# Graph attention plus graph layer on eight cores: the opening's q stack, first bias tiles, weight high parts and second q group rearranged

**Profiler page.** One profiled execution on the slowest core, in us unless ns is written; L12 is line 12 of the kernel. 1 busy time (PEld: TensorE's weight loads), 2 busy tenths in 40 slices (PEclk: granted clock), 3 DMA queues, 4 the chain that ended last, 5 costly groups with the idle time before them and its releaser, 6 DMA issues.

```text
span 344.4 us, 5649 instructions; the slowest of 8 cores (341.1 to 344.4 us)
## 1 busy us (share of the span) xinstructions
PE 312.1 (91%) x1940; PEld 249.6 (72%) x1940; DVE 243.9 (71%) x575; ACT 189.6 (55%) x392; POOL 127.4 (37%) x132
## 2 busy tenths in 40 slices
PE   1669999999999989999999999999899999999950
PEld 0458966765776656576689969998698987988840
DVE  2698667676868898776756973678654585598786
ACT  3578778875878888787651444127411273123431
POOL 1028339940003430035040448833241032543555
PEclk9969999999999999999999999999999999999985
DMA  6563664696332239000006400200000000000022
GB/s 137 184 183 77 162 176 98 162 259 143 86 87 50 58 80 301 34 2 2 3 3 216 141 0 2 69 2 1 0 2 0 0 3 0 0 2 1 2 91 91
DMA packets 18140, 25.02 MB, mean 73 GB/s; under 512 B 3392, under 2 KB 11072, under 8 KB 18112
## 3 DMA queue, kind: packets, MB, share of 16 engines
q1 hardware_dynamic: 18112, 24.66, 26.4%
HBM read 14.95 MB, written 1.57 MB: 48 GB/s over the span
## 4 chain that ended last, share of the span: by engine, by line
PE 61%; DVE 17%; ACT 6%; issue 5%; DMA 5%; SPq 4%; POOL 2%; POOLq 0%; DVEq 0%; ACTq 0%
PE bank L623 12%; PE bank L473 9%; PE bank L440 7%; PE bank L692 7%; PE bank L466 6%; PE bank L489 6%; PE bank L648 6%; PE bank L674 3%; PE bank L447 3%; DVE e_row L1105 3%; DMA q_stack<-q_lo_part 2%; SPq L353 2%; DMA x_raw<-in_xT 2%; ACT e_row L829 2%; DVE sm L999 2%
## 5 line engine op out<-in xcount | busy, mean ns | idle before, releaser
L999 DVE CUSTOM_DVE_ANT_0 sm<-bank,bias 128x512 f32<-128x512 f32 x96 | 65.2, 683 | 26.5 <-PE bank L466 25.8
L784 ACT ACTIVATE sm<-sm,least 128x512 f32<-128x512 f32 x96 | 69.4, 724 | 18.1 <-DVE least L999 17.6
L473 PE MATMUL bank<-ident,sm 128*128 128x128 f32 x384 | 57.7, 273 | 2.1 <-DVE pT L1008 1.5
L473 PEld LDWEIGHTS bank<-ident,sm 128*128 128x128 f32 x384 | 47.1, 140 | 13.3 <-issue 3.2
L466 PE MATMUL bank<-k_stack,q_stack 96*128 96x512 f32 x96 | 43.5, 453 | 5.1 <-DMA q_stack<-q_hi_part 5.1
L440 PE MATMUL bank<-xs,weights 128*128 128x512 f32 x108 | 35.7, 456 | 8.0 <-ACT xs L761 8.0
L792 ACT COPY pT<-bank 128x512 f32<-128x512 f32 x48 | 27.7, 578 | 13.3 <-PE bank L473 12.9
L466 PEld LDWEIGHTS bank<-k_stack,q_stack 96*128 96x128 f32 x96 | 18.5, 193 | 20.5 <-issue 12.5
L1008 DVE COPY pT<-bank 128x512 f32<-128x512 f32 x48 | 32.9, 685 | 0.0
L1401 POOL TENSOR_TENSOR e_part<-e_row,e_part 128x512 fp32r<-128x512 f32 x12 | 17.0, 1415 | 39.2 <-ACT e_part L834 39.2
L623 PE MATMUL bank<-xs,weights 128*128 128x512 f32 x108 | 30.0, 410 | 1.4 <-DVE m_left L1076 1.4
(11 more groups left out here) (143 smaller groups left out, 578.8 us busy)
## 6 DMA issues: line engine op xcount, KB each, us to landing
q_stack<-q_hi_part SPq DMA_DIRECT2D x48, 64.0 KB, 2.0
k_stack<-k_hi_part SPq DMA_DIRECT2D x40, 64.0 KB, 2.2
aT<-in_adjT SPq DMA_DIRECT2D x2, 1024.0 KB, 8.3
x_raw<-in_xT SPq DMA_DIRECT2D x6, 256.0 KB, 4.4
y<-in_x SPq DMA_DIRECT2D x2, 768.0 KB, 8.6
q_stack<-q_lo_part SPq DMA_DIRECT2D x20, 64.0 KB, 2.2
bias<-in_adj SPq DMA_DIRECT2D x2, 512.0 KB, 7.1
bias<-in_adj SPq DMA_DIRECT2D x1, 1024.0 KB, 7.1
```

What stands on the lines that cost most here:

```text
L473: last = nc.tensor.transpose(ps_t[T % 2][:, m * P:(m + 1) * P], sm[:, T % RING, m * P:(m + 1) * P], ident[:, :])
L784: nc.scalar.activation(tile, tile, ACT.Exp, bias=least[:, T % RING:T % RING + 1], scale=-1.0, accum_out=sums[G % 2][:, n, j:j + 1]).then_i ...
L999: nc.vector.tensor_tensor_reduce(out=sm[:, T % RING, :], in0=ps_s[T % 3][:, :], in1=bias[u][:, t // HG, :], scale=1.0, scalar=BIG, op0=ALU ...
```

**Timings so far.**

| | before |
|---|---|
| runs | 344.80, 347.11, 347.23 us; median 347.11 |
| profiled execution: its own time | 346.17 us |
| span of its slowest core, of all cores | 344.4 us, 341.1 to 344.4 us |
| PE (TensorE matmul) busy | 312.1 us, 91% |
| DVE (VectorE) busy | 243.9 us, 71% |
| ACT (ScalarE) busy | 189.6 us, 55% |
| POOL (GpSimd) busy | 127.4 us, 37% |
| chain that ended last | PE 61%, DVE 17%, ACT 6%, issue 5%, DMA 5%, SPq 4%, POOL 2% |

**Computes.**

```python
# x (16, 512, 384), adj (16, 512, 512), 12 heads of 32
q, k, v = split_heads(x @ Wq + bq), split_heads(x @ Wk + bk), split_heads(x @ Wv + bv)
s = einsum('bhqd,bhkd->bhqk', q, k) / sqrt(32) + beta * adj[:, None]
s = where(adj[:, None] > 0, s, -9e15)
x = layernorm(x + merge_heads(softmax(s) @ v))
h = x
for l in range(2):                                  # the second part of the kernel
    m_left, m_right = h @ W_left[l].T, h @ W_right[l].T
    u = tri_mix(h @ m_left.T, h @ m_right.T, adj) / sqrt(384)
    e = exp(u) * adj
    ctx = e / (e.sum(2) + 1e-10) @ (h @ W_lin[l].T + b_lin[l])
    h = relu(ln_a[l] * standardize(ctx) + ln_b[l])
out = layernorm(x + h)
```

**Change tried.**

- Of the 8 DMAs that move the two high copies of q in group 0, SyncE issues four (place 0) and GpSimd four (place 2), with a semaphore of their own. SyncE issues the second part of the Wk load behind its four, no longer ahead of them. The small loads of bq, bk and beta go from SyncE to ScalarE's queue.
- The high parts of the remaining columns of Wq and Wk and of all of Wv are made by GpSimd, behind its DMAs, and no longer by ScalarE.
- The first bias tiles are made in two VectorE operations each, no longer three, and the first of them after the copies into the stacks. The low part of the rest of Wq follows mask 0, and bias tile 1 follows mask 1 (before: mask 0).
- TensorE runs ten 128x128 matmuls of the identity at the start. Parts 0 and 1 of the second q group stand before the first score; its k group is one tile later.

```diff
-    PE_Q = {1: (0, 1, 2), 2: (10, 11, 12), 3: (at(1, 3), at(1, 8), at(1, 9))}
+    PE_Q = {1: (-2, -1, 2), 2: (10, 11, 12), 3: (at(1, 3), at(1, 8), at(1, 9))}
-    PE_K = {1: (2, 3, 4), 2: (11, 12, 13)} | {G: tuple(at(G - 2, t) for t in (8, 9, 10)) for G in (3, 4, 5)}
+    PE_K = {1: (3, 4, 5), 2: (11, 12, 13)} | {G: tuple(at(G - 2, t) for t in (8, 9, 10)) for G in (3, 4, 5)}
-    W_V = (1, 2)
+    W_V = 2
+    WARM = 10
...
# SyncE
-        for dst, src in ((bq_col, bq), (bk_col, bk)):
-            sp.dma_start(dst[:, :], src).then_inc(loads, 16)
-        sp.dma_start(beta_neg[:, :], beta.partition_broadcast(P)).then_inc(loads, 16)
         load_adj(0, slice(0, 2), adj_first)
         load_columns(stage1, Wq, slice(P, D), wq_staged[1])
+        sp.wait_ge(q_hi, 1)
+        for j in range(HG):
+            sp.dma_start(q_stack[0][0:HD, j, :].bitcast(F32),
+                         q_part[0][j * HD:(j + 1) * HD, :].bitcast(F32)).then_inc(q_stacked, 16)
         load_columns(wk_stage, Wk, slice(P, D), wk_staged[1])
-        sp.wait_ge(q_hi, 1)
-        for place in (0, 2):
-            for j in range(HG):
-                sp.dma_start(q_stack[0][place * HD:(place + 1) * HD, j, :].bitcast(F32),
-                             q_part[0][j * HD:(j + 1) * HD, :].bitcast(F32)).then_inc(q_stacked, 16)
         load_columns(wv_stage, Wv, slice(0, D), wv_staged)
...
# TensorE
                 if T == 0:
                     pe.wait_ge(q_stacked, stacked_upto(q_stacked, 0))
+                    pe.wait_ge(q_stacked_pool, HG * 16)
...
+        pe.wait_ge(ident_ready, 2)
+        for _ in range(WARM):
+            nc.tensor.matmul(ps_o[:, 0:P], ident[:, :], ident[:, :], start=True, stop=True)
         for w, hi, lo, to, done in ((w_q, wq_hi, wq_lo, ps_w[0], q_done), (w_k, wk_hi, wk_lo, ps_w[1], k_done)):
...
-        pe.wait_ge(ident_ready, 2)
+        part_of_q(1, 0)
+        part_of_q(1, 1)
         for T in range(TILES):
...
# ScalarE
+        for dst, src in ((bq_col, bq), (bk_col, bk)):
+            act.dma_start(dst[:, :], src).then_inc(loads, 16)
+        act.dma_start(beta_neg[:, :], beta.partition_broadcast(P)).then_inc(loads, 16)
         first_hi(w_q, stage1, slice(0, P), SCALE, wq_staged[0], wq_hi)
...
-        first_hi(w_q, stage1, slice(P, D), SCALE, wq_staged[1], wq_rest_hi)
...
-        first_hi(w_k, wk_stage, slice(P, D), 1.0, wk_staged[1], wk_rest_hi)
...
-            if T == W_V[0]:
-                first_hi(w_v, wv_stage, slice(0, D), 1.0, wv_staged, wv_hi)
...
# VectorE
-            nc.vector.tensor_scalar(bias[0][:, n, :], bias[0][:, n, :], beta_neg[:, 0:1], None,
-                                    ALU.mult).then_inc(step, 1)
-            dve.wait_ge(step, 3 * n + 2)
-            nc.vector.tensor_tensor(bias[0][:, n, :], bias[0][:, n, :], oT[:, :], ALU.add).then_inc(step, 1)
+            nc.vector.scalar_tensor_tensor(bias[0][:, n, :], bias[0][:, n, :], beta_neg[:, 0:1], oT[:, :], ALU.mult,
+                                           ALU.add).then_inc(step, 1)
...
-        first_bias(0)
         part_lo(0, ps_w[0], q_hi, bq_col, q_part, q_stacked, q_lo)
         place(q_part[1], q_lo, q_stack[0], 1)
         part_lo(0, ps_w[1], k_hi, bk_col, k_part, k_stacked, k_lo)
         place(k_part[0], k_hi, k_stack[0], 1)
-        first_lo(w_q, stage1, slice(P, D), SCALE, wq_rest_hi, wq_rest_lo)
+        first_bias(0)
         for T in range(TILES):
             G, t = divmod(T, SUBS)
             mask(T)
             if T == 0:
+                first_lo(w_q, stage1, slice(P, D), SCALE, wq_rest_hi, wq_rest_lo)
+            if T == 1:
                 first_bias(1)
-            if T == W_V[1]:
+            if T == W_V:
                 first_lo(w_v, wv_stage, slice(0, D), 1.0, wv_hi, wv_lo)
...
# GpSimd
+        def first_hi(w, stage, columns, scale, staged, hi):
+            pool.wait_ge(staged, 16)
+            nc.gpsimd.tensor_scalar(w[:, 0, :, columns], stage[:, :, columns], scale, None, ALU.mult).then_inc(hi, 1)
...
+        pool.wait_ge(q_hi, 1)
+        for j in range(HG):
+            pool.dma_start(q_stack[0][2 * HD:3 * HD, j, :].bitcast(F32),
+                           q_part[0][j * HD:(j + 1) * HD, :].bitcast(F32)).then_inc(q_stacked_pool, 16)
+        first_hi(w_q, stage1, slice(P, D), SCALE, wq_staged[1], wq_rest_hi)
+        first_hi(w_k, wk_stage, slice(P, D), 1.0, wk_staged[1], wk_rest_hi)
+        first_hi(w_v, wv_stage, slice(0, D), 1.0, wv_staged, wv_hi)
         pool.wait_ge(wk_rest_hi, 1)
```

More of the change, by code:

```diff
@@ L196, in build @@
     placed_act, placed_dve = sem("placed_act"), sem("placed_dve")
-    q_stacked, k_stacked = sem("q_stacked"), sem("k_stacked")
+    q_stacked, k_stacked, q_stacked_pool = sem("q_stacked"), sem("k_stacked"), sem("q_stacked_pool")
     s_done, masked, exp_done = sem("s_done"), sem("masked"), sem("exp_done")
@@ L261, in stacked_upto @@
         if stacked is q_stacked:
-            return G * STACK_DMAS + 2 * HG * 16
+            return G * STACK_DMAS + HG * 16
         return G * STACK_DMAS - (HG * 16 if G else 0)
@@ L768, in part_hi @@
                 act.wait_ge(placed_dve, 2 * HG)
+            if G == 1 and stacked is q_stacked:
+                act.wait_ge(q_stacked_pool, HG * 16)
             wait(act, stacked, stacked_upto(stacked, G - 1))
@@ L995, in mask @@
                 elif t // HG < 2:
-                    dve.wait_ge(first_bias_step, 3 * (t // HG + 1))
+                    dve.wait_ge(first_bias_step, 2 * (t // HG + 1))
                 else:
@@ L1054, in first_bias @@
                 dve.wait_ge(adj_first, 16)
-            wait(dve, step, 3 * n)
+            wait(dve, step, 2 * n)
             nc.vector.tensor_scalar(oT[:, :], bias[0][:, n, :], 0.0, NEG, ALU.is_le, ALU.mult).then_inc(step, 1)
-            dve.wait_ge(step, 3 * n + 1)
-            nc.vector.tensor_scalar(bias[0][:, n, :], bias[0][:, n, :], beta_neg[:, 0:1], None,
-                                    ALU.mult).then_inc(step, 1)
-            dve.wait_ge(step, 3 * n + 2)
-            nc.vector.tensor_tensor(bias[0][:, n, :], bias[0][:, n, :], oT[:, :], ALU.add).then_inc(step, 1)
+            dve.wait_ge(step, 2 * n + 1)
+            nc.vector.scalar_tensor_tensor(bias[0][:, n, :], bias[0][:, n, :], beta_neg[:, 0:1], oT[:, :], ALU.mult,
+                                           ALU.add).then_inc(step, 1)
         def feature_lo(k, c):
```

**Outcome.** New time over old: 1.0118, so slower.

The changed kernel takes 350.73 us (median of 6 runs, 348.96 to 351.82) against 346.94 us for the kernel before (median of 6 runs): a ratio of 1.0118, 95% interval 1.0074 to 1.0161. It is slower. One of the six runs of the kernel before, at 362.03 us, was disturbed; it is in that median and not in the ratio. The profiled execution took 348.96 us; its slowest core has a span of 347.1 us.

What follows compares the result with a forecast made beforehand. The opening was taken as bound by latency, then TensorE; 2.4 us less TensorE work, partly taken back by VectorE, left a gain of 1 to 2 us kept to the end: 345.6 us, range 342.6 to 348.4.

Steps and rivals of the forecast that it cites:

- the term for VectorE: VectorE waits in order for Wv before mask 3, at 28 us against 27.10, taking back part of TensorE's gain.
- The forecast of mask 3: GpSimd makes Wk's and Wv's high parts, 1.85 + 2.8 us from roughly 22 us; mask 3 follows at 28 us.
- The strongest way to a slower kernel: GpSimd's DMA issues and three whole-weight operations delay later work 4 to 5 us, starving TensorE: about 349.5 us; slower chance 0.12.
- The stack: Opening: half of eight transfer issues leave SyncE, so the q stack completes about 2.4 us earlier, near 18 us.
- the six matmuls in front of the first score: Second q group's matmuls fill TensorE's gap from 18.0 to 20.4 us; the first score starts where it did.
- A second term: With six matmuls moved ahead of the first score, the next scores have 2.4 us less TensorE work between them.
- The warming matmuls: Ten matmuls at TensorE's start, counted as nothing because a gap follows before the first projection.
- The gap named as the reason: TensorE's warming matmuls were to end some 2 us before the first projection, leaving a gap again.

**Why the prediction was wrong.**

**The outcome.** The kernel became slower by 1.18% (3.8 us in the medians). 345.6 us was forecast, 1.5 us below the 347.11 us known then. The main cause is the making of the weights' high parts on GpSimd: with them back on ScalarE the changed kernel took 347.45 us, no longer measurably slower than before (ratio 1.0029, interval 0.9993 to 1.0065), and put alone into the kernel before they made it 0.90% slower (0.48 to 1.31%).

**The step that failed is the size of the term for VectorE.** The prediction put mask 3 at 28 us (27.10 before on core 1, the slowest and the one that was read; the median of the cores is 26.77), and from that the seventh score near 29 us and a gain of 1 to 2 us. Mask 3 starts at 30.50 and the seventh score at 31.96 (before: 29.64), medians of the eight cores. The forecast of mask 3 was Wv's high part ready at 26.65 us (22 + 1.85 + 2.8) and its low part behind it. It went wrong in three pieces, again by medians. Wv's high part is ready at 27.35 us, mainly as the operation on 128x1152 takes 3.12 to 3.64 us on GpSimd and not 2.8. VectorE turns to Wv's low part at 27.97 us, since on half of the cores it was itself stuck in the bias tile. And the low part takes 2.68 us, not 1.35, as GpSimd is by then at Wk's low part.

**What was missing is that the two engines keep each other out.** The prediction counted only the wait for a result. A bias operation of 0.75 us took 3.30 us when GpSimd had begun its operation 0.13 us before it, and ended 0.31 us behind GpSimd's; when VectorE began 0.10 us earlier, it took its 0.75 us and GpSimd 3.64 instead of 3.13. A kernel in which ScalarE made the real high parts and GpSimd only did the same operations into a scratch tile lost 1.9 us by the ends of its cores against the one without them, with no result on VectorE's path to wait for. The Trainium skill, SBUF — State Buffer, section "Who interferes with whom", has this rule: VectorE and GpSimd share one pair of ports, and an operation of VectorE with two inputs in SBUF, or in a mode that uses both ports, and one of GpSimd that reads SBUF hold it for a whole instruction, whoever begins first. The traces agree on which operations collide: the masks, with one input in PSUM, took 0.67 to 0.69 us in all 471 cases that began beside GpSimd's work (10 to 45 us, all eight traces), and the expensive collisions above lasted to the end of GpSimd's operation. They don't agree with "a whole instruction" everywhere. On core 7 of the changed kernel the same bias operation began 1.64 us into GpSimd's work on Wk and took its 0.75 us, and GpSimd took 2.64 us instead of 2.14. There GpSimd was held up in the middle of its instruction; the measurement decides.

Even in the kernel before (core 1) the operation that multiplies a bias tile by beta took 1.93 us when it began 0.20 us behind GpSimd's subtraction for Wk, and 0.49 us without it. The trace showed that ahead of the change:

```profile
13.23 0.49 DVE L1058 TENSOR_SCALAR bias<-bias,beta_neg 128x512 f32<-128x512 f32 x1
...
21.84 1.85 POOL L1437 TENSOR_TENSOR weights<-att,weights 128x768 fp32r<-128x768 f32 x1 [19.17 <-ACT weights L838]
22.04 1.93 DVE L1058 TENSOR_SCALAR bias<-bias,beta_neg 128x512 f32<-128x512 f32 x1
```

**The strongest way to a slower kernel was named, and came true in part.** It blamed three operations on GpSimd that delay Wk's low part, the bias tiles and, through Wv, mask 3; mask 3 was indeed the place. It did not name that the engines hold each other up, which is more than half of the loss. One condition of it was wrong: issuing DMAs on GpSimd was not dear, 2.25 us for four, as on SyncE (2.50). It put the time at 349.5 us, and 350.73 was measured; that the two are close is partly luck.

**The stack came nearly as forecast, and the six matmuls in front of the first score too.** The prediction had the stack of q complete near 18 us and the six matmuls of the second q group end at 20.4, so that the first score starts where it did. The last transfer landed at 18.2 us (19.4 before) and the first score started at 20.46 (medians of the eight cores). On the core that was read it had stood at 20.16; the median before was 19.52, so the median core lost 0.9 us here. The prediction looked at no other wait of the first score, which also needs ScalarE's fifth copy of k into its stack. In the kernel before that copy ends at 18.69 us, so a shorter stack alone could gain 0.8 us at most. With the high parts on ScalarE and the rest of the change in place the copy ends at 19.67 and is what releases the first score, at 19.94 and 0.4 us later than before. The copy is late as x's last chunk was ready 0.5 us and k's first part 1.0 us later than before. What makes x's chunk late was not tried.

**A second term failed: the six matmuls moved forward were worth nothing behind mask 1.** They were to leave the next scores 2.4 us less TensorE work between them. With the high parts on ScalarE mask 1 came 1.69 us earlier, but mask 3 0.16 us later, the seventh score only 0.4 us earlier (29.22 us against 29.64), and the cores ended 0.3 us later. Between masks 0 and 3 VectorE has 6.5 us of work (masks, the low parts of the rest of Wq and of Wv, bias tile 1) and no idle time on most cores; in the kernel before it had 6.1 us there. Moving the low part of Wq's rest behind mask 0 put 0.95 us more into just this stretch, and the fused bias operation did not offset it. That this order is what took the gain is read from the traces; no kernel with the old order was run.

**The warming matmuls were rightly counted as nothing.** Taking them out left the time where it was (1.0018 against 1.0029, both with the high parts on ScalarE). The gap named as the reason lies a little later than forecast: they end at 5.6 to 6.2 us, at the first projection matmul, and the next one starts 2.3 to 3.5 us behind that one.

What stays open: the 0.3 us that the rest of the change costs in the traces lies inside its interval. With the high parts on ScalarE the changed kernel is still 0.3 us ahead at mask 32 and 0.4 us behind at mask 40; what turns it there was not tried.

**What to carry to other kernels.**

Work moved to an idle GpSimd is not free for VectorE: before moving it, look for operations of VectorE in the same microseconds whose inputs all lie in SBUF, and count for each up to what is left of GpSimd's operation. An engine that runs in program order passes such a delay on to everything behind it, so a low part that waits for another engine may do better behind the tiles that don't need it (not tried here). And before pricing a shortened wait, ask of every other wait of the same instruction when it ends: here the second one ended 0.8 us earlier, and that was the most there was to gain.

**What the runs showed of the hardware.**

- Where both engines want SBUF at once, the one that begins first mostly makes the other pay. With VectorE first by 0.10 us: 0.75 us and 3.64 us; with GpSimd first by 0.13 us: 3.30 us and 3.12 us. So cores of the same kernel lose the same time in two different ways.
- GpSimd does not always keep VectorE out to its end. Core 7 of the changed kernel, in which VectorE begins 1.64 us into GpSimd's operation, loses nothing on VectorE and 0.50 us on GpSimd. On core 4 VectorE's low part of Wq took 1.48 us instead of 0.95 and was done 0.5 us ahead of GpSimd:

```profile
23.01 2.64 POOL L1346 TENSOR_SCALAR weights<-att 128x768 fp32r<-128x768 f32 x1 [4.38 <-DMA att<-in_Wk]
...
24.65 0.75 DVE L1061 SCALAR_TENSOR_TENSOR bias<-bias,beta_neg,oT 128x512 f32<-128x512 f32 x1
```

```profile
21.36 2.14 POOL L1346 TENSOR_SCALAR weights<-att 128x768 fp32r<-128x768 f32 x1 [3.03 <-DMA att<-in_Wk]
...
21.52 1.48 DVE L962 SCALAR_TENSOR_TENSOR weights<-stage,weights 128x768 fp32r<-128x768 f32 x1
```

- High parts on GpSimd take two to three times as long as on ScalarE: 2.14 us against 0.84 for 128x768, 3.13 against 1.16 for 128x1152 (fp32).
- Ten early matmuls of 128 columns brought full clock (2.4 GHz) at 5.8 us on core 1 of the kernel with the high parts on ScalarE, but TensorE then stood nearly still, and the clock was back at half (1.2 GHz) from 9.2 to 16.0 us, under the projections. Without them the projections of core 1 ran at half clock as well, up to 14.4 us. The time was the same within its noise.
- The granted clock of 1.00 in 7 to 13 us of the kernel before is no full speed: its first record of the clock on the profiled core lies at 12.88 us. Its matmuls of 512 columns start 0.43 us apart up to 12.7 us, as they do where the record says 0.50, and 0.23 us apart from 13.0 us on.
